# Edge results kept in edge order, and a node stage between the two edge stages of a graph network

**Profiler page.** How to read it: one execution, slowest core, us unless ns; L and a number is a source line. 1 busy time by engine, 2 the same in 40 slices (tenths; PEclk the granted TensorE clock), 3 DMA queues, 4 the chain that set the end, 5 groups by cost and what they waited for, 6 DMA issues and landing times. The chain is left out here.

```text
span 7280.9 us, 132657 instructions
## 1 busy us (share of the span) xinstructions
PE 5933.1 (81%) x34252; PEld 4382.3 (60%) x34252; DVE 6175.9 (85%) x19145; ACT 3266.3 (45%) x7159; POOL 4955.6 (68%) x5304
## 2 busy tenths in 40 slices
PE   7688888887888888876777777776799999999999
PEld 3477777776777777763444444443566666666666
DVE  8788888887888787867888888876999999999998
ACT  0255555553222222223444344443466666666665
POOL 0266666667777777766777777775666666666665
PEclk9799999998888888885666666666899999999999
DMA  0155555554333433321112222221222222222221
GB/s 4 54 187 187 187 187 184 187 184 160 113 119 117 122 119 123 121 82 49 51 53 54 55 56 56 56 56 46 63 73 73 73 70 73 73 71 72 73 73 58
DMA packets 564823, 694.73 MB, mean 95 GB/s; under 512 B 124095, under 2 KB 328038, under 8 KB 564714
## 3 DMA queue, kind: packets, MB, share of 16 engines
q1 hardware_dynamic: 483178, 529.13, 22.6%
q0 software_dynamic: 81536, 164.42, 7.9%
HBM read 348.94 MB, written 359.88 MB: 97 GB/s over the span
## 5 line engine op out<-in xcount | busy, mean ns | idle before, releaser
L938 DVE TENSOR_TENSOR e_prod<-e_target,e_ps_aggs 128x2048 f32<-128x2048 f32 x392 | 870.1, 2281 | 286.2 <-PE e_ps_sum L1008 286.2
L1121 POOL DMA_INDIRECT e_rows<-x,index x784 | 780.9, 996 | 240.2 <-issue 239.6
L1008 PE MATMUL e_ps_sum<-ident,e_prod 128*128 128x128 f32 x6272 | 873.7, 303 | 0.0
L1748 PEld LDWEIGHTS n_ps_y<-n_w,n_hidden 128*128 128x128 f32 x6272 | 776.6, 191 | 140.9 <-issue 95.6
L1748 PE MATMUL n_ps_y<-n_w,n_hidden 128*128 128x128 f32 x6272 | 846.2, 281 | 0.0
L1008 PEld LDWEIGHTS e_ps_sum<-ident,e_prod 128*128 128x128 f32 x6272 | 842.6, 161 | 0.0
L1743 PE MATMUL n_ps_hid<-n_x3T,n_w 128*128 128x512 f32 x1568 | 791.0, 607 | 0.4 <-ACT n_x3T L1531 0.4
L1477 POOL TENSOR_TENSOR n_scales<-n_spreads,n_half 128x8 f32<-128x8 f32 x196 | 320.6, 1636 | 663.4 <-DVE n_spreads L1645 663.4
L1549 ACT ACTIVATE n_normed<-n_rectified,n_shift,n_scales 128x128 f32<-128x128 f32 x784 | 323.0, 482 | 503.8 <-POOL n_shift L1479 503.8
L1537 ACT ACTIVATE n_hidden<-n_ps_hid,n_b 128x512 f32<-128x512 f32 x784 | 511.6, 676 | 56.4 <-PE n_ps_hid L1743 56.4
L873 POOL DMA_INDIRECT x<-e_outrow,index x392 | 446.1, 1138 | 127.0 <-issue 118.2
(11 more groups left out here) (271 smaller groups left out, 16259.2 us busy)
## 6 DMA issues: line engine op xcount, KB each, us to landing
sources<-tb_source SPq DMA_DIRECT2D x196, 256.0 KB, 2.2
targets<-tb_weight SPq DMA_DIRECT2D x196, 256.0 KB, 2.8
targets<-tb_x SPq DMA_DIRECT2D x196, 256.0 KB, 3.1
x<-tb_x SPq DMA_DIRECT2D x196, 256.0 KB, 3.3
e_same<-same SPq DMA_DIRECT2D x196, 256.0 KB, 3.2
attended<-e_zeros SPq DMA_DIRECT2D x98, 512.0 KB
n_rows<-x SPq DMA_DIRECT2D x196, 256.0 KB, 2.6
n_attended<-attended SPq DMA_DIRECT2D x196, 256.0 KB, 2.8
```

Source lines behind the costliest of these rows:

```text
L938: v.tensor_tensor(prod[:, j, :, :].rearrange("p k (h d) -> p k h d", h=HEADS0), target[:, slot, j, 0:C].rearrange("p (h k o) -> p k h o", ...
L1008: last = pe.matmul(into, prod[:, j, k, :], ident[:, :], start=False, stop=(k == MIX - 1), is_transpose=True)
L1121: pool.indirect_dma_start(rows[:, slot, k, :], None, dram["x1"], bass.IndirectOffsetOnAxis(ap=column_of(keep, GE, k // TILES, g, k % TILES ...
L1748: last = pe.matmul(p_y[slot % 2][:, j, :], hidden[:, k, j * P:(j + 1) * P], w2[:, k, :], start=False, stop=(k == CH - 1 and j == TILES - 1))
```

**Starting point.**

| what | value |
|---|---|
| median of 3 runs | 7281.98 us (7278.09 to 7295.86) |
| profiled execution, its own time | 7282.18 us |
| its span | 7280.9 us |
| TensorE busy | 5933.1 us (81%) |
| VectorE busy | 6175.9 us (85%) |
| ScalarE busy | 3266.3 us (45%) |
| GpSimd busy | 4955.6 us (68%) |
| bytes moved | 694.73 MB |

**Task.**

```python
h = jnp.maximum(_layernorm(x), 0.0)
x = x + _L0_gnn_ref(h, edge_index, bases_W, comb_W, comb_b, bias)      # sums, mean, max, std of messages
h = jnp.maximum(_layernorm(x), 0.0)
x = x + _L1_gnn_ref(h, edge_index, edge_attr_4, ...)

def _L1_gnn_ref(x, edge_index, edge_attr, ...):
    xn = _layer_norm(x, ln1_g, ln1_b)
    q, k, v = xn @ Wq + bq, xn @ Wk + bk, xn @ Wv + bv
    e = edge_attr @ We
    alpha = sum(q[dst] * (k[src] + e)) / sqrt(d)                        # by head
    attn = segment_softmax(alpha, dst)
    out = segment_sum(attn * (v[src] + e), dst)
    x_r = xn @ Wskip + bskip
    beta = sigmoid(concat([out, x_r, out - x_r]) @ Wbeta)
    x = x + beta * x_r + (1.0 - beta) * out
    x2 = _layer_norm(x, ln2_g, ln2_b)
    return x + relu(x2 @ W1 + b1) @ W2 + b2
```

**Change tried.** Preparation also finds, for each node, the place of its last edge in edge order (a node without edges gets one of 512 rows that hold zeros). `edges0` and `edges1` store all rows in edge order with one plain transfer a group instead of four scatters. The new stage `middle` goes over the nodes 1024 at a time: it gathers the `edges0` row of each node's last edge, adds it to `x1`, makes both norms and the skip projection, and stores four tables. `edges1` then gathers rows that are normed already and also computes the attended row's share of the gate by two small matmuls a tile. `nodes1` gathers the attended row of each node, loads the tables, and works on 1024 nodes a step.

```diff
 def prepare(...):
+            for b in range(2):
+                last = v.tensor_tensor_scan(upto[:, b, :], zero_row[0:HB, :], counts[:, b, :], 0.0, ALU.add, ALU.add)
...
+                v.tensor_copy(keep["last"][:, j, :], turned[j][:, GN:2 * GN])
 def tables(...):
                 for h in range(2):
-                    sp.dma_start(group_rows(dram["targets"], GN * GROUP, 2 * g + h)[0][:, :, C:2 * C],
-                                 x1[:, slot % 2, h * TILES:(h + 1) * TILES, :]).then_inc(s_store[slot % 2], 16)
                     sp.dma_start(group_rows(dram["x1"], GN * GROUP, 2 * g + h)[0],
 def edges0(...):
+            def store(g, slot, turn):
+                sp.wait_ge(s_out, g + 1)
+                sp.sem_inc(s_go, 1)
+                sp.dma_start(dram["mixed"][bass.ds(g * GROUP, GROUP), :].rearrange("(j p) c -> p j c", p=P), outrow[:, slot % 2, :, :]).then_inc(s_store[slot % 2], 16)
...
-            skewed(pool, GE, (gather_sources, 0), (gather_targets, 1), (scatter, 4), peel=GE, width=4)
+            skewed(pool, GE, (gather_sources, 0), (gather_targets, 1), peel=GE, width=4)
...
                     if after(g, 1):
-                        v.wait_ge(s_sum, g)
+                        v.wait_ge(s_sum, TILES * (g - 1) + j + 1)
...
                     pe.wait_ge(s_prod, TILES * g + j + 1)
-                    pe.matmul(into, target[:, slot, j, C:2 * C], ident[:, :], start=True, stop=False, is_transpose=True)
                     for k in range(MIX):
-                        last = pe.matmul(into, prod[:, j, k, :], ident[:, :], start=False, stop=(k == MIX - 1), is_transpose=True)
-                last.then_inc(s_sum, 1)
+                        last = pe.matmul(into, prod[:, j, k, :], ident[:, :], start=(k == 0), stop=(k == MIX - 1), is_transpose=True)
+                    last.then_inc(s_sum, 1)
+def middle(nc, shape, keep, dram, prm):
...
+            def load(g, slot, turn):
+                if after(g, 4):
+                    sp.wait_ge(s_first[slot], 64 * turn)
+                    sp.sem_inc(s_go, 1)
+                for h in range(2):
+                    sp.dma_start(halves(rows[:, slot], h), group_rows(dram["x1"], GN * GROUP, 2 * g + h)[0]).then_inc(s_rows[slot], 16)
+
+            def store_first(g, slot, turn):
+                sp.wait_ge(s_hidden, g + 1)
+                sp.sem_inc(s_go, 1)
+                for h in range(2):
+                    sp.dma_start(group_rows(dram["x1"], GN * GROUP, 2 * g + h)[0], halves(rows[:, slot], h)).then_inc(s_first[slot], 16)
+                    sp.dma_start(group_rows(dram["hidden"], GN * GROUP, 2 * g + h)[0], halves(hidden[:, slot], h)).then_inc(s_first[slot], 16)
...
+            skewed(sp, GM, (load, 0), (store_third, 4), (store_second, 3), (store_first, 2), width=4)
...
+                for k in range(T2):
+                    pool.indirect_dma_start(mixed[:, slot, k, :], None, dram["mixed"],
+                                            bass.IndirectOffsetOnAxis(ap=last_edge(keep, 2 * g + k // TILES, k % TILES), axis=0)).then_inc(s_mixed[slot], 16)
...
+            def rectify(g, slot, turn):
+                two = slot % 2
+                act.wait_ge(s_shift[0], g + 1)
...
+                for j in range(T2):
+                    last = act.activation(hidden[:, slot, j, :], rows[:, slot, j, :], ACT.Relu,
+                                          scale=scale[0][:, two, j:j + 1], bias=shift[0][:, two, j:j + 1])
+                last.then_inc(s_hidden, 1)
...
+            skewed(act, GM, (columns, 3), (first_roots, 1), (rectify, 1), (second_roots, 2), (normalise, 2), width=4)
...
+            skewed(v, GM, (add, 1), (first_stats, 1), (put_skip_first, 3), (first_sums, 1), (second_stats_begin, 2), (first_means, 1),
+                   (second_stats_end, 2), (first_variance, 1), (second_sums, 2), (first_invert, 1), (second_means, 2), (first_shifts, 1),
+                   (second_variance, 2), (put_skip_second, 3), (second_invert, 2), (second_shifts, 2), width=4)
...
+            skewed(pe, GM, (turns, 3), (skips, 3), width=4)
 def edges1(...):
-            skewed(pool, GE, (gather, 0), (scales, 1), (scatter, 5), peel=GE, width=4)
+            skewed(pool, GE, (gather, 0), peel=GE, width=4)
...
-            skewed(act, GE, (columns, 2), (barriers, 2), (exponents, 3), (query_value, 2), (normalise, 1), width=4)
+            skewed(act, GE, (columns, 2), (exponents, 3), (query_value, 2), width=4)
...
-            skewed(v, GE, (first_norms, 1), (running_top, 3), (accumulate, 4), (finish, 5), (score, 2), width=4)
+            skewed(v, GE, (running_top, 3), (accumulate, 4), (finish, 5), (score, 2), width=4)
...
                     pe.transpose(p_numer[:, j, :], numer[:, slot, j * P:(j + 1) * P], ident[:, :])
-                    last = pe.transpose(p_denom[:, j, :], denom[:, slot, j * P:(j + 1) * P], ident[:, :])
+                    pe.matmul(p_head[:, j, 0, :], denom[:, slot, j * P:(j + 1) * P], picks[:, 0, :], start=True, stop=True)
+                    last = pe.matmul(p_head[:, j, 1, :], numer[:, slot, j * P:(j + 1) * P], picks[:, 1, :], start=True, stop=True)
 def nodes1(...):
+            skewed(pool, GM, (gates, 1), (gather, 0), peel=GM, width=4)
...
+            skewed(act, GM, (columns, 3), (relu_at(0), 3), (relu_at(1), 3), (roots, 2), (relu_at(2), 3), (relu_at(3), 3), (normalise_at(0), 2),
+                   (relu_at(4), 3), (normalise_at(1), 2), (normalise_at(2), 2), (relu_at(5), 3), (normalise_at(3), 2), (normalise_at(4), 2),
+                   (relu_at(6), 3), (normalise_at(5), 2), (normalise_at(6), 2), (relu_at(7), 3), (normalise_at(7), 2), width=4)
...
+            skewed(v, GM, (logits, 1), (differs, 1), (finish_second, 4), (inner_stats, 2), (sums, 2), (betas, 1), (means, 2), (inverted, 1),
+                   (variance, 2), (residuals, 2), (invert, 2), (finish_first, 3), (shifts, 2), (blends, 1), (inners, 1), width=4)
...
-            skewed(pe, GN, (ups_first, 5), (turns, 1), (down_first, 5), (skips, 1), (down_second, 5), (turns3, 4), (mlp_last, 5), width=4)
+            skewed(pe, GM, (mlp, 3), (turns, 2), width=4)
```

More of the change, by code:

```diff
@@ L314, in _ @@
             pe.wait_ge(s_parts, 2)
+            pe.wait_ge(s_upto, 1)
+            for b in range(2):
+                last = pe.transpose(turned[4][0:1, b * HB:(b + 1) * HB], upto[:, b, GROUP - 1:GROUP], ident[0:HB, 0:HB])
+            last.then_inc(s_offset, 1)
+            pe.wait_ge(s_upto, 2)
+            for b in range(2):
+                last = pe.transpose(turned[5][0:HB, b:b + 1], total_row[:, b * HB:(b + 1) * HB], ident[0:1, 0:1])
+            last.then_inc(s_offset, 1)
+            pe.wait_ge(s_place, 1)
             for j in range(TILES):
                 for b in range(2):
-                    last = pe.transpose(turned[j][:, b * HB:(b + 1) * HB], counts[:, b, j:GROUP:TILES], ident[0:HB, 0:HB])
+                    pe.transpose(turned[j][:, b * HB:(b + 1) * HB], counts[:, b, j:GROUP:TILES], ident[0:HB, 0:HB])
+                    last = pe.transpose(turned[j][:, GN + b * HB:GN + (b + 1) * HB], upto[:, b, j:GROUP:TILES], ident[0:HB, 0:HB])
                 last.then_inc(s_node, 1)
@@ L334, in __call__, with last_edge @@
         self.eng.wait_ge(self.sem, self.at)
[L337 to L380, removed]
+def last_edge(keep, g, j):
+    return keep["last"][:, j, g:g + 1]
 def column_of(keep, GE, kind, g, j):
@@ L827, in edges0 @@
         s_same = [m.sem(f"same{i}") for i in range(4)]
-        s_scatter = [m.sem(f"scatter{i}") for i in range(2)]
+        s_store = [m.sem(f"store{i}") for i in range(2)]
         s_fill = m.sem("fill")
@@ L1027, in edges1 @@
         heads = m.sb("heads", [C, C])
-        rows = m.sb("rows", [P, 2, K, C])
+        rows = m.sb("rows", [P, 4, K, C])
         attr = m.sb("attr", [P, 2, TILES, EDGE_C])
[L1030 to L1043, removed]
+        barrier = m.sb("barrier", [P, 4, GROUP])
+        beta_col = m.sb("beta_col", [C, 3])
+        picks = m.sb("picks", [C, 2, HEADS1])
         xT = m.sb("xT", [P, 2, 2, GROUP])
@@ L1087, in _ @@
             sp.dma_start(norm[:, 1:2], ln_b.rearrange("(p o) -> p o", o=1)).then_inc(s_weights, 16)
+            for i in range(2):
+                sp.dma_start(beta_col[:, i:i + 1], Wbeta[2 * i * C:(2 * i + 1) * C, :]).then_inc(s_weights, 16)
             sp.wait_ge(s_zero, 1)
@@ L1143, in _ @@
-            skewed(pool, GE, (gather, 0), (scales, 1), (scatter, 5), peel=GE, width=4)
-            for i in range(2):
-                pool.wait_ge(s_scatter[i], 64 * (GE // 2))
+                    pool.indirect_dma_start(rows[:, slot, k, :], None, dram["normed"],
+                                            bass.IndirectOffsetOnAxis(ap=column_of(keep, GE, k // TILES, g, k % TILES), axis=0)).then_inc(s_rows[slot], 16)
+            skewed(pool, GE, (gather, 0), peel=GE, width=4)
         @block.scalar
@@ L1148, in _ @@
         def _(act):
-            def normalise(g, slot, turn):
-                slot %= 2
```

(177 more changed lines are left out.)

773 lines of the change are left out of this document (410 added, 363 removed).

**Predicted.** Each stage had its own limit: GpSimd in the first edge stage, TensorE and VectorE nearly full in the node stage. Sum: 7282 - 240 - 300 - 370 - 10 + 1300 = 7662 us; predicted 7660, range 7200 to 8000.

**Effect.** The edit cost 14.2% of the run time.

The changed kernel takes 8315.17 us (median of 4 runs, 8313.4 to 8318.85) against 7280.03 us for the kernel before in the same runs. The ratio is 1.1418 with a 95% interval of 1.1398 to 1.1438, so it is 14% slower.

A forecast was written before the change was run, and what follows sets the result against it.

The forecast's parts named there:

- first edge stage: In `edges0`, four of twelve GpSimd transfers go, TensorE comes next at 13.5 us a group: 1320 us, 240 us saved.
- second edge stage: In `edges1`, a step of 15.3 us if the clock rises to about 0.8: 1500 us, 300 us saved.
- last node stage: In `nodes1`, skip matmuls and a turn go; TensorE about 1650 us, with stalls 1850 us: 370 us saved.
- new node stage: The stage `middle`, added whole: an estimated 13.3 us for each step of 1024 nodes, 1300 us more.
- preparation and first table: Before the edge stages: the first table was to save 10 us.
- TensorE's loop stays: In `edges1`: 13.2 us busy at clock 0.63, about 2.7 us waiting for the score operand, 1.2 us for turned rows.
- The strongest way to end faster: New stage at GpSimd's pace (1020 us), `edges1` 1400 us, `nodes1` 1700 us: 7130 us; chance of faster 0.22.

**Why the prediction was wrong.**

The prediction said slower, 7660 us with a range up to 8000 us; 8315 us was measured. The direction was right, the size was not: a loss of 380 us was forecast and 1035 us came. The stages of the traces, term by term:

| term | forecast, us | measured, us |
|---|---|---|
| first edge stage | -240 | -295 |
| second edge stage | -300 | +312 |
| last node stage | -370 | -441 |
| new node stage | +1300 | +1455 |
| preparation and first table | -10 | +5 |
| sum | +380 | +1036 |

**The main cause of the measured outcome** is the new node stage, 1455 us against 736 us that the first edge stage and the last node stage give back, together with a second edge stage that grew from 1800 to 2112 us because TensorE ran there at half clock. Both parts were shown by taking away what makes them. With the new stage's skip projection one step later and its copies two steps later, that stage took 1050 us and the kernel 7905.94 us. With unused transposes in TensorE's two idle gaps of the second edge stage, that stage took 1320 us at a clock of 0.96 and the kernel 7533.11 us. With both the kernel took 7121.32 us, 2.1% below the kernel before.

**The step that failed** is "TensorE's loop stays": the second edge stage was priced as TensorE's old loop of 13.2 us busy, with a clock lifted to about 0.8 by the shorter step, 1500 us, 300 us saved. The loop did not stay. The change put eight matmuls of four columns a group in the place of four transposes of the denominators, and the prediction gave them neither a time nor an effect on the clock. GpSimd stopped being the limit, as forecast (its gathers wait 1027.4 us for TensorE), and TensorE's loop became it; but the granted clock fell from 0.63 to 0.50, and the loop takes 2112 / 98 = 21.6 us. This one term is off by 612 us, most of the 655 us by which the median missed the forecast.

For the loop that the prediction did price, its argument held. With the head matmuls replaced by the four transposes of before (and the gate's share left out), the shorter step lifted the clock from 0.63 to 0.73 and the stage took 1513 us, beside the 1500 us forecast. That this comes so close is partly luck: at a clock of 0.8 the prediction's own terms give 13.2 x 0.63 / 0.8 + 2.7 + 1.2 = 14.3 us a step, not the 15.3 us that it wrote; 15.3 us is what they give at 0.73.

So the head matmuls cost 599 us there. About 206 us of it is their own time at half clock: with the four transposes of the sums they take 3.8 us a group (5407.60 to 5411.41 us), against 1.7 us for four transposes of sums and four of denominators, also at half clock. The rest, some 390 us, is an estimate by difference of what the lower clock cost the other work.

The stage stood at half clock with two things together, and left it when either went. One is new, the head matmuls; the other is old, the idle gaps of 1.16 us and 2.33 us a step, which were 1.16 us and 2.35 us before the change. Without the head matmuls, with the gaps kept, the clock was 0.69 and the stage 1490 us; with the four transposes in their place 0.73 and 1513 us; with the head matmuls kept and the gaps filled 0.96 and 1320 us. What exactly about the four-column matmuls kept the clock low was not isolated. TensorE's busy share is no guide here: it rose, from 1296 of 1800 us or 72% to 1748 of 2112 us or 83%, while the clock fell, and in part it rose because the clock fell, since the same work takes longer at half clock.

The Trainium skill, page "TensorE: Matmul & The Clock Gate", section "Part 1: The HAM clock gate (the "warmup" mystery)", says that "the default state is throttled, and activity releases the throttle", between two levels of 1.2 and 2.4 GHz. The two levels agree with this case, where a 512-column pair takes 2.07 us at 0.50 and 1.12 us at full clock. That the stage at 83% busy stayed at the lower level shows that a busy row of the profile must not be read as a promise of the higher one.

**The new stage** was forecast with the right mechanism and too small a size. The forecast was 13.3 us a step, from VectorE's work, ScalarE's activations between the shift of one norm and the root of the other, and copied columns that hold up VectorE's skip copy. The trace shows both waits in every step, 2.4 us for the root and 4.2 us for the skip matmuls, and a step of 14.8 us. VectorE's own work took 7.7 us a step, less than the 9 us forecast, so the forecast left 13.3 - 9 = 4.3 us for waits that took 6.6 us. How it split them it does not say. The granted clock of 0.53 there may be part of it: the skip matmuls kept TensorE busy for 403.4 us against 231.1 us in the last stage before, and half of the difference, for those before the first copy, is an estimated 0.9 us a step. That the wait for the skip matmuls was the larger fault is shown by the later slot for them, which took 405 us off the stage.

**The strongest way to end faster**, a new stage at GpSimd's pace (1020 us), a second edge stage of 1400 us and a last stage of 1700 us for 7130 us in all, was a fair picture of what the change can give: with the later skip projection and the filled gaps, these stages took 1050, 1310 and about 1780 us. It did not happen because nothing in the change as made brought those two conditions about.

**The smaller terms.** The first edge stage saved 55 us more than forecast. Its VectorE is busy for 1239.86 of 1265 us, so it stopped at VectorE and not at TensorE: the wait for the sums fell from 286.2 us to 1.1 us, and TensorE's clock rose from 0.82 to 0.92. The change does two things there, it takes the scatters out and hands the sums over tile by tile; how much each gave was not separated. The last stage saved 71 us more than forecast; it is TensorE's now, 1614.73 of 1780 us. Dropping one of the two stores of the first table saved nothing: from 285 us on, the stage took 1415 us at 181 GB/s before and 1420 us at 145 GB/s after, so transfers were not its limit.

**What to carry to other kernels.**

Work that is moved into a stage of its own is paid at that stage's step time, not at its busy time: walk once around the step through every engine, and give results that another engine makes late in the step a later slot, which here took 405 us off 1455 us with no other edit. When the limit of a stage passes to TensorE, price its loop as the change leaves it, with every small matmul that the change adds, and at both clock levels before counting on the higher one. If a stage stands at half clock, unused transposes in its idle gaps are a quick test of how much the clock costs, and may stay as the repair, as they did here.

**What was not expected of the hardware.**

A stage in which TensorE was busy for 83% of the time ran at a granted clock of 0.50 throughout, while the same stage at 72% before had 0.63. Adding 2156 transposes that nothing uses made it 792 us shorter (2112 to 1320 us). A pair of passes with four columns took 0.43 to 0.57 us in the profile's durations at half clock, as much as a single-pass transpose of 128 columns (0.42 us) or more. The two weight loads of such a pair took 0.55 to 0.58 us in the same step, so it looks to be paid by its weights and not by its columns; no run varied the columns. The indirect gathers cost GpSimd 1.2 to 1.3 us for 128 rows in every stage and from every table: (740.5 + 233.9) / 784 = 1.24 us in the second edge stage, (761.5 + 236.0) / 784 = 1.27 us in the new one with the later skip projection.
